# Swapping two TensorE steps of an attention slot, and moving a running sum from VectorE to GpSimd in the late routing

## The diff under test

In a slot of TensorE, the scores of index 2 of pair q1 are issued ahead of the transposes "3a" of the same pair (the transposes of unit 0's probabilities). In LATE, `r_cum` runs on GpSimd and no longer on VectorE; the function that calls it has another name. In the slots of attention it ran on GpSimd already.

```diff
-        def route_cum(e, i, c):
+        def route_pool_first(e, i, c):
             b = batch(i, 2)
             if c == 6 and b is not None:
                 r_cum(e, b)
...
                 if q1.live:
+                    pe_scores(e, q1, 2)
                     pe_turn_prob(e, q1, "3a")
-                    pe_scores(e, q1, 2)
                 if q2.live:
                     pe_out(e, q2)
...
-                route_cum(e, i, c)
+                route_pool_first(e, i, c)
...
                         route_dve(e, i, c)
-
-                        route_cum(e, i, c)
                         route_dve_last(e, i, c)
...
                 @block.gpsimd
                 def _(e):
                     for i, c in LATE:
+                        route_pool_first(e, i, c)
                         route_pool(e, i, c)
```

## What the kernel has to compute

```python
mod = (silu(c) @ wmod).reshape(8, 6, 1, 128)          # x: (8, 512, 128)
sa, ca, ga, sb, cb, gb = (mod[:, k] for k in range(6)) # ga, gb: kept at 0.25 or more in size
h = layernorm(x) * (1 + ca) + sa
q, k, v = split(h @ W_qkv)                 # 16 heads of 64; q and k rotated
x = x + ga * (causal_softmax(q @ k.T / 8) @ v) @ W_out
h = layernorm(x) * (1 + cb) + sb
p = softmax(h @ gate_w.T + bias)           # 8 experts, the best 2, renormalised
y = sum over the 2 experts: p_e * (gelu(h @ w_up[e].T) @ w_down[e].T)
out = x + gb * (layernorm(y) + h)
```

## The kernel as it stood

| | before |
|---|---|
| time, median of 3 (range) | 1098.23 us (1092.55 to 1102.26) |
| the profiled execution: time / span | 1092.55 / 1090.7 us |
| PE busy | 930.5 us (85%) |
| DVE busy | 862.0 us (79%) |
| ACT busy | 717.5 us (66%) |
| POOL busy | 570.1 us (52%) |

### One profiled run, no edit

One profiled execution on the slowest core, in us unless ns is written; L12 is line 12 of the kernel. 1 busy time (PEld: TensorE's weight loads), 2 busy tenths in 40 slices (PEclk: granted clock), 3 DMA queues, 4 the chain that ended last, 5 costly groups with the idle time before them and its releaser, 6 DMA issues. The chain is left out here.

```text
span 1090.7 us, 20160 instructions
## 1 busy us (share of the span) xinstructions
PE 930.5 (85%) x6154; PEld 666.0 (61%) x6154; DVE 862.0 (79%) x1759; ACT 717.5 (66%) x1897; POOL 570.1 (52%) x635
## 2 busy tenths in 40 slices
PE   2369999999999999999999999999996179999800
PEld 1246766676666667666666666666664168887600
DVE  6638888888888888898898788889876469978617
ACT  2237777777777777777777777777774256666504
POOL 2333543643656366555636655563673606767710
PEclk9969999999999999999999999999998579999955
DMA  6022223223222322222232222223122657666334
GB/s 218 20 54 69 55 50 72 50 49 78 55 55 67 82 50 63 76 64 55 65 80 53 63 75 66 55 66 83 45 57 98 242 197 245 237 226 232 125 100 132
DMA packets 67226, 104.26 MB, mean 96 GB/s; under 512 B 11115, under 2 KB 49912, under 8 KB 63536
## 3 DMA queue, kind: packets, MB, share of 16 engines
q1 hardware_dynamic: 59056, 90.53, 28.8%
q0 software_dynamic: 4992, 8.94, 2.5%
q10 hardware_dynamic: 3072, 3.51, 0.9%
HBM read 21.09 MB, written 15.50 MB: 34 GB/s over the span
## 5 line engine op out<-in xcount | busy, mean ns | idle before, releaser
L1093 POOL TENSOR_TENSOR four<-four 128x512 f32<-128x512 f32 x128 | 161.0, 1279 | 329.4 <-DVE ot L1039 201.9
L916 ACT ACTIVATE prob<-ps,nmax 128x512 f32<-128x512 f32 (+3 forms) x512 | 263.9, 529 | 76.3 <-DVE nmax L1016 71.1
L1016 DVE TENSOR_REDUCE nmax<-ps 128x2 f32<-128x1024 f32 (+3 forms) x256 | 211.0, 824 | 8.8
L835 PE MATMUL ps<-ident,prob 128*128 128x128 f32 x1280 | 191.5, 279 | 9.4 <-ACT probt L937 4.2
L835 PEld LDWEIGHTS ps<-ident,prob 128*128 128x128 f32 x1280 | 142.8, 141 | 58.9 <-ACT prob L916 35.3
L1097 POOL TENSOR_TENSOR qk_lo<-four,qk_hi 128x512 fp32r<-128x512 f32 x128 | 162.0, 1287 | 0.0
L857 PE MATMUL ps<-probt,val 128*64 128x512 f32 (+3 forms) x1024 | 153.6, 442 | 0.2 <-ACT probt L937 0.2
L1009 DVE TENSOR_TENSOR ps<-ps,tri 128x256 f32<-128x256 f32 x256 | 109.3, 427 | 49.7 <-PE ps L814 49.1
L944 ACT CAST qk_hi<-four 128x512 fp32r<-128x512 f32 x128 | 79.4, 621 | 99.0 <-POOL four L1093 98.7
L1503 POOL DMA_INDIRECT results<-y,to_i x92 | 103.0, 1119 | 69.2 <-DVE y L1347 44.1
L937 ACT COPY probt<-ps 128x512 f32<-128x512 f32 (+2 forms) x256 | 124.7, 521 | 19.9 <-PE ps L835 17.8
(11 more groups left out here) (215 smaller groups left out, 2176.2 us busy)
## 6 DMA issues: line engine op xcount, KB each, us to landing
four<-four SPq DMA_DIRECT2D x256, 128.0 KB
wt<-wall SPq DMA_DIRECT2D x23, 1024.0 KB
xg<-slots SPq DMA_DIRECT2D x23, 288.0 KB
hb<-h_hi SPq DMA_DIRECT2D x64, 64.0 KB, 2.1
hb<-h_lo SPq DMA_DIRECT2D x64, 64.0 KB, 2.0
y<-results SPq DMA_DIRECT2D x8, 512.0 KB, 7.4
x_all<-in_x SPq DMA_DIRECT2D x4, 512.0 KB, 9.8
h_hi<-rows SPq DMA_DIRECT2D x8, 256.0 KB
```

What stands on the lines that cost most here:

```text
L835: mm = e.transpose(ps[:, PT + at % 2, at_block * P:(at_block + 1) * P], prob[:, unit, kk * P:(kk + 1) * P], ident[:])
L916: e.activation(prob[:, unit, 0:w], ps[:, bank_s(idx) + j, 0:w], ACT.Exp, bias=nmax[:, q.par, idx, j:j + 1], accum_out=den[:, q.par, 2 * i ...
L1016: e.tensor_reduce(nmax[:, q.par, idx, :], ps[:, bank:bank + 2, 0:w], AX.X, ALU.max, negate=True).then_inc(v_max, 1)
L1093: e.tensor_tensor(qk[:, cols], tt[:, cols], ur[:, cols], op=ALU.add).then_inc(g_qk, 1)
```

## A guess before measuring

The prediction took TensorE to bound attention, nearly always busy at full clock in slots of about 12 us. It summed 1098 + 25 for the swap, LATE at 0, less a little for slots with slack: 1121 us, range 1106 to 1131.

## Timing with the edit

Run time went up by 0.89%.

The change made the kernel slower by just under 1%: 1108.95 us in the median (1108.32 to 1109.8, 5 runs) for 1098.59 us (1092.55 to 1102.26, 5 runs), a ratio of 1.0089 (1.0059 to 1.0119). Timed twice more on other chips it gave 1.0084 (1.0057 to 1.0110) and 1.0061 (1.0043 to 1.0078).

What follows compares the result with a forecast made beforehand.

Steps and rivals of the forecast that it cites:

- Where the stall comes from: Attention slot: swapped, index 2 still starts at 526.05, behind unit 1's exponential; TensorE idles about 0.5 us, "3a" comes behind.
- What a bare slot loses: Attention slot: each loses 0.3 to 0.6 us, 0.4 in the mean, less where unit 1's exponential ends earlier.
- That only 2 us go back for slots with slack, so that 64 slots cost 25 us less 2: Attention: the loss is paid anew in each slot, about 25 us over 64 pairs, less a little for slack.
- the strongest way to the other side: Idle time taken back by later work, earlier scores shortening VectorE's chain, LATE 4 us sooner: 1092 us; faster by over 1%: 0.03.
- the foretold 25 us: Attention: the swap's loss of 0.4 us in the mean per slot, about 25 us over 64 pairs.
- LATE, the routing behind attention, at 0 with 3 us either way: LATE: sums queuing on GpSimd cost time, a later VectorE weight split may quicken factor steps; net 0, 3 us either way.
- the 1 to 4 us foretold: LATE: sums of the last batches queue on GpSimd behind its factors or scatters, costing 1 to 4 us.

## Looking back

### Why the prediction was right in its direction and wrong in its size

The forecast was 1121 us, 23 us slower; measured were 1108.95 us, 10 us slower, and 7 and 8 us slower on two other chips. The main cause of the loss is the swap of the two TensorE steps in attention: with the swap alone the kernel took 1110.74 us, beside 1112.37 with the whole change and 1105.7 with none of it on the same chip.

A slot, below, is TensorE's work for one of the 64 pairs of heads, and a bare slot is one in which nothing else waits and TensorE has no step of the router, which picks the experts for an earlier batch.

**Where the stall comes from: right.** The scores of row tile index 2 (384 columns wide) overwrite PSUM banks that both exponentials of index 0 must have read. In the old order the transposes of the first exponential's result filled the time until the second was done. With the swap TensorE waits for ScalarE's exponential ahead of the scores of index 2, 56 times and 27.9 us between 100 and 780 us of the span, where it had no such wait.

**What a bare slot loses: right in size, in part for another reason.** Foretold were 0.4 us in the mean (0.3 to 0.6), since the second exponential would end somewhat earlier in other slots than in the one shown. A bare slot went from 11.27 to 11.68 us, 0.41. But the exponential did not end earlier: in the median TensorE lost 0.61 us ahead of index 2, as in the slot shown, and 0.20 came back since the transposes and the output projection took less time to their next steps in their new places (0.49 us for 0.59, 0.89 for 0.99). The prediction had no such term, so that the number fits is partly luck.

**That only 2 us go back for slots with slack, so that 64 slots cost 25 us less 2: this is the step that failed.** The stall was indeed paid anew in nearly every slot, 22.9 us over the 61 slots measured. But 14.0 us came back elsewhere, and 8.9 were left. The prediction took the slot shown for the mean slot. The slots of before weren't all bare: 11.27 us in the bare ones, 11.87 in the mean. The busy share of TensorE, 9 tenths and more, hid this, since the long slots were some 0.3 to 1.9 us longer than the bare ones, some of it the router's own matmuls on TensorE. What the prediction named as the strongest way to the other side, that idle time is taken back by later work, is what happened to more than half of the loss.

**What gave it back.** There is a second loop in the slot: TensorE projects q and k, VectorE multiplies, four transfers carry the rotated halves to other partitions, GpSimd adds, ScalarE splits the sum and then copies the values out of the bank that the next projection needs. In a bare slot of the kernel before, this copy was done 0.32 us before TensorE came for the bank. When the transfers were late, it was not, and TensorE waited: 5 times between 100 and 780 us, each time one slot behind a sum that the transfers had released. With the change the copy has 0.66 us to spare in a bare slot, and these waits are gone, though the transfers release the sum about as often as before (16 times for 18). That this loop can hide most of the stall was shown by taking its transfers out. With the router moved behind attention, the swap cost 8.7 us with the transfers (1189.0 for 1180.32) and 25.0 us without them (1187.52 for 1162.49). So the foretold 25 us is what the swap costs where nothing else sets the pace, and about 16 of them were already lost in that kernel with the transfers.

In the kernel as it is, with the router in the slots, the transfers are only a part of it. Of the 14.0 us, 6.0 came back ahead of the slot's first transposes, 5.8 of them one slot behind a sum released by the transfers. Another 2.2 came back ahead of index 0, 1.9 of them in the slot of each batch in which ScalarE has the router's rows ahead of its exponentials, so the router's work takes in some of the stall too. The other 5.8 us, 3.3 of them between index 0 and the transposes behind it, were not told apart by a run. Why the transfers are late in some slots is open as well.

**LATE, the routing behind attention, at 0 with 3 us either way: held.** The mechanisms were as foretold: the sums wait on GpSimd behind the layernorm factors or the scatters, VectorE's weight split starts later, and the factor steps, no longer beside it, fell from 2.12 to 0.20 us. The price of the queue was more than the 1 to 4 us foretold: TensorE waited 3.99 and 5.35 us for the two sums, for 0.39 and 0.54 before. The stage took only 1.9 us more, and with this part alone the kernel's ratio was 1.0010 (0.9998 to 1.0023), which can't be told from no change.

### What to carry to other kernels

Before a stall is multiplied by the number of iterations, take the period of every iteration from the trace and not of one: where the mean lies above the period of the bare ones, look for what holds the long ones. Here a second loop and the router's work did, and more than half of the new stall went into time that was lost there already. Of two steps of which one can start later than the other, try the later one behind, even if its result is wanted sooner; here the transposes filled the gap exactly, and the other order cost 0.41 us in a bare slot. And small work moved off a busy engine in a serial stage may wait longer in its new queue than it took in the old one: here TensorE waited 3.99 us for a sum for 0.39.

### What the runs showed of the hardware

- GpSimd's elementwise steps on 128x4 numbers took 2.09 and 2.12 us while VectorE subtracted two 128x2048 tensors in SBUF, and 0.20 us when it didn't. A scatter's instruction on GpSimd took 2.86 us beside that subtraction and 0.96 us without. The Trainium skill, GPSIMD Engine Reference, section 1 (Specifications), says that GpSimd's SBUF interfaces are shared with VectorE, with contention where a VectorE instruction has two SBUF inputs; the traces agree.
- Issuing the same four transfers took SyncE's queue 2.46 us in most slots and 2.7 to 4.1 us in some (12 of 64 in the kernel before were over 2.6 us). Why is open; no run looked at it.
- The same four transposes took, in the median, 0.59 us to the next step ahead of the 64-row score matmuls and 0.49 us between those and the output projection; the projection, in its turn, 0.99 us behind the scores and 0.89 us behind the transposes.
